# Second cross attention normalised after its value products, and the last block of the first mixture added by 0/1 products

### What is the reference?

```python
def _L0_ffn_ref(h, ...):                        # h: 1024 x 512
    logits = h @ router_weight.T + router_bias
    top_vals, top_idx = jax.lax.top_k(logits, 2)
    scores = zeros.at[arange(T)[:, None], top_idx].set(softmax(top_vals))
    gate, up = gate_up[..., ::2], gate_up[..., 1::2]     # h @ gate_up_proj[e] + bias[e]
    act = (clip(up, -7, 7) + 1.0) * (min(gate, 7) * sigmoid(1.702 * min(gate, 7)))
    expert_out = act @ down_proj[e] + down_proj_bias[e]
    return einsum('te,eth->th', scores, expert_out)

def _L1_xattn_ref(x, context, ...):             # 16 heads of 32
    q = rms_norm(linear(x, q_w, q_b), norm_q_w)
    k, v = rms_norm(linear(ctx_txt, ...)), linear(ctx_txt, v_w, v_b)
    k_img, v_img = rms_norm(linear(ctx_img, ...)), linear(ctx_img, v_img_w, v_img_b)
    probs = softmax(einsum('bqhd,bkhd->bhqk', q, k) / sqrt(32))
    return linear(attention(q, k, v) + attention(q, k_img, v_img), o_w, o_b)

x = x + _L0_ffn_ref(_layernorm(x), ...)
x = x + _L1_attn_ref(_layernorm(x), ...)
x = x + _L1_xattn_ref(_layernorm(x), ctx_2048, ...)
```

### What was edited?

First mixture: only blocks 0 to 13 are stored and gathered, and all eight gathers are issued by GpSimd once block 13 is stored. The result of block 14 stays in the core as a pair of parts; 0/1 matrices, made earlier by VectorE from the row places, pick its rows by products on TensorE, and VectorE adds them with a weight of their own. The weights of the two experts are computed earlier. The order of VectorE's work around the normalisation of A1 changes, and A1's filler products are cut from 8 to 3.

Second cross attention: the values get a 33rd column per head, of ones (masked for the tile that both parts share). The exponentials are transposed undivided, image and text sums go to separate columns of the accumulator, and after every four heads the result is turned back, divided, added and turned again. VectorE copies half of the transposed exponentials out of PSUM. The casts of the queries are all done before the first minima, and GpSimd's splitting of the weights waits for the last of them.

```diff
-        VB = sbuf("VB", [P, 9, 512])
+        VB = sbuf("VB", [P, 9 * NH * 33])
...
-        XD, YD = dram("f0_rows_in", (ROWS0, D)), dram("f0_rows_out", (ROWS0, D))
+        XD, YD = dram("f0_rows_in", (ROWS0, D)), dram("f0_rows_out", (LATE * P, D))
...
+        def f0_dve_late(v):
+            first = float(LATE * P)
+            v.wait_ge(*when("v_step", ("tw", 2)))
+            v.wait_ge(*when("spot_i", 0))
+            v.tensor_scalar(late_spot[:], spot_f[:], -first, None, ALU.add)
+            v.tensor_scalar(in_late[:, 0], spot_f[:], first, None, ALU.is_ge)
+            v.tensor_scalar(in_late[:, 1], spot_f[:], first - 1, None, ALU.min).then_inc(*mark("v_step", ("late", 0)))
+            v.wait_ge(*when("v_step", ("late", 0)))
+            v.tensor_copy(early_i, in_late[:, 1].rearrange("p k t -> p (k t)")).then_inc(*mark("v_step", ("early_i", 0)))
+            v.tensor_tensor(in_late[:, 0], in_late[:, 0], tw[:, 0:3:2, :], ALU.mult).then_inc(*mark("v_step", ("late", 1)))
+            v.wait_ge(*when("v_step", ("late", 1)))
+            v.wait_ge(*when("v_step", ("early_i", 0)))
+            v.tensor_tensor(tw[:, 0:3:2, :], tw[:, 0:3:2, :], in_late[:, 0], ALU.subtract)
+            v.tensor_tensor(tw[:, 1, :], in_late[:, 0, 0], in_late[:, 0, 1], ALU.add).then_inc(*mark("v_step", ("late", 2)))
+            picks_of = lambda t: LATE_PICKS[:, t * P:(t + 1) * P]
+            for k in range(2):
+                if k:
+                    v.wait_ge(*when("v_step", ("late", 3)))
+                for t in range(NT):
+                    at = late_spot[:, k, t:t + 1]
+                    if k:
+                        ins = v.scalar_tensor_tensor(out=picks_of(t), in0=STEPS_ROW, scalar=at, in1=picks_of(t),
+                                                     op0=ALU.is_equal, op1=ALU.add)
+                    else:
+                        ins = v.tensor_scalar(picks_of(t), STEPS_ROW, at, None, ALU.is_equal)
+                ins.then_inc(*mark("v_step", ("late_picks", 0) if k else ("late", 3)))
...
         def f0_pool_gather(pool, tiles):
 
             if 0 in tiles:
-                for b in (BLOCKS - 2, BLOCKS - 1):
+                pool.wait_ge(*when("v_step", ("early_i", 0)))
+                for c in (TEXT_JOBS - 2, TEXT_JOBS - 1):
+                    pool.wait_ge(*when(f"key_stored{c % 2}", c))
+                pool.wait_ge(*filled(("F0", "xT", BLOCKS - 2)))
+                for b in (LATE - 2, LATE - 1):
                     pool.wait_ge(*when(f"out_rows{b % 2}", b))
             for t in tiles:
                 for k in range(2):
                     n = k * NT + t
-                    pool.indirect_dma_start(QS[:, n, :].bitcast(F32), None, YD,
-                                            bass.IndirectOffsetOnAxis(ap=spot_i[:, n:n + 1], axis=0)).then_inc(
+                    pool.indirect_dma_start(EARLY[n], None, YD,
+                                            bass.IndirectOffsetOnAxis(ap=early_i[:, n:n + 1], axis=0)).then_inc(
                                                 *mark(f"rows_back{t}", k, 16))
...
+        def f0_pe_late_picks(pe):
+
+            pe.wait_ge(*when("v_step", ("late_picks", 0)))
+            turn(pe, ("F0", "E"), LATE_PICKS, ALLB)
+
+        def f0_pe_late(pe, t):
+
+            key = ("F0", "late", t)
+            ps = open_bank(pe, key, LATE_RING)
+            pe.wait_ge(*freed(("F0", "d", LATE)))
+            pe.wait_ge(*freed(("F0", "E")))
+            for hl in range(2):
+                ins = pe.matmul(ps, whole(1, 0)[:, t, :], whole(2 + LATE % 2, hl), start=hl == 0, stop=hl == 1)
+            ins.then_inc(*fills(key))
...
             x1_pe_context(pe, TEXT_JOBS, "k")
+            for t in range(NT):
+                f0_pe_late(pe, t)
             x1_pe_context(pe, TEXT_JOBS + 1, "k")
...
             x1_dve_rows(v, 4)
             f0_bias_lo(v)
+            f0_dve_weights(v)
+            f0_dve_late(v)
             x1_dve_normed(v, 4)
...
             split_lo(v, "X1ki")
-            x1_dve_rows(v, TEXT_JOBS)
-            split_lo(v, "A1kv")
-            x1_dve_rows(v, TEXT_JOBS + 1)
-            v.wait_ge(*when("tw_exp", 0))
-            v.tensor_scalar(tw[:, 2, :], tw[:, 1, :], 1.0, None, ALU.add).then_inc(*mark("v_step", ("tw", 0)))
-            v.wait_ge(*when("v_step", ("tw", 0)))
-            v.reciprocal(tw[:, 0, :], tw[:, 2, :]).then_inc(*mark("v_step", ("tw", 1)))
-            v.wait_ge(*when("v_step", ("tw", 1)))
-            v.tensor_tensor(tw[:, 2, :], tw[:, 1, :], tw[:, 0, :], ALU.mult).then_inc(*mark("v_step", ("tw", 2)))
-            v.wait_ge(*filled(("F0", "lg")))
-            v.tensor_reduce(EYES, ident[:, :].rearrange("p (b j) -> p j b", b=4), AX.X, ALU.add).then_inc(*mark("eyes", 0))
             for t in range(NT):
                 ins = v.tensor_scalar(SEL_EYE[:, t, :], ident[:], cs("sel", t), None, ALU.mult)
             ins.then_inc(*mark("sel_eye", 0))
-            split_lo(v, "A1q0")
+            split_lo(v, "A1kv")
+            f0_dve_late_lo(v, LATE)
+            x1_dve_rows(v, TEXT_JOBS)
+            a1_dve_late_add(v, 0)
+            f0_dve_back(v, 0)
+            a1_dve_norm(v, 0)
+            a1_dve_late_add(v, 1)
+            a1_dve_late_add(v, 3)
+            f0_dve_back(v, 1)
+            a1_dve_norm(v, 1)
+        def f0_dve_late_lo(v, b):
+            key = ("F0", "d", b)
+            v.wait_ge(*when("hi", key))
+            v.wait_ge(*filled(key))
+            v.tensor_tensor(whole(2 + b % 2, 1), grid(bank(key)), whole(2 + b % 2, 0).bitcast(F32), ALU.subtract).then_inc(
+                *frees(key))
...
             x1_act_square(act, 3)
+            act.wait_ge(*when("tw_gap", 0))
+            act.activation(tw[:, 1, :], tw[:, 0, :], ACT.Exp).then_inc(*mark("tw_exp", 0))
             f0_bias_hi(act)
...
+            f0_act_late_hi(act, LATE)
+            split_hi_act(act, "A1q0")
+            act.activation(SCR[:, 0, 15:16], ones[:, 0:1], ACT.Exp)
...
-            f0_pool_gather(pool, (0, 1, 2))
+            f0_pool_gather(pool, range(NT))
...
+            ln_lo(v, "A1", 0)
+            a1_dve_late_add(v, 2)
+            f0_dve_back(v, 2)
+            a1_dve_norm(v, 2)
+            ln_lo(v, "A1", 1)
+            f0_dve_back(v, 3)
+            a1_dve_norm(v, 3)
+            ln_lo(v, "A1", 2)
+            v.wait_ge(*filled(("F0", "E")))
+            v.tensor_reduce(EYES, ident[:, :].rearrange("p (b j) -> p j b", b=4), AX.X, ALU.add).then_inc(*mark("eyes", 0))
+            x1_dve_rows(v, TEXT_JOBS + 1)
             ln_lo(v, "A1", NT - 1)
+            split_lo(v, "A1q0")
...
+        STEPS1 = [(kt, kt, 0) for kt in range(SPLIT + 1)] + [(kt, kt + 1, 1) for kt in range(SPLIT, NC)]
+        STEPS_A, STEPS_B = range(0, 5), range(5, len(STEPS1))
...
         def x1_pe_turns(pe, h):
-            pe.wait_ge(*when("x1_probs", h))
+            for part in range(2):
+                pe.wait_ge(*freed(("X1", "s", h, part)))
             for j in range(2):
                 turn(pe, ("X1", "pT", h, j), x1_probs(h)[:, j * 512:(j + 1) * 512], PT_RING2)
...
-        def x1_pe_values(pe, first):
-            key = ("X1", "acc")
-            if first == 0:
-                open_bank(pe, key, (6,))
-            for h in (first, first + 1):
+        def x1_pe_values(pe, p, steps):
+            m, half = divmod(p, 2)
+            key = ("X1", "acc", m)
+            if 0 in steps:
+                if half == 0:
+                    open_bank(pe, key, (6,))
+                if p == 0:
+                    pe.wait_ge(*when("x1_ones", 0))
+                for h in (2 * p, 2 * p + 1):
+                    for j in range(2):
+                        pe.wait_ge(*freed(("X1", "pT", h, j)))
+            for n in steps:
+                kt, tile, part = STEPS1[n]
+                cols = slice(256 * half + P * part, 256 * half + P * part + P)
                 for j in range(2):
-                    pe.wait_ge(*freed(("X1", "pT", h, j)))
-            steps = [(kt, 0) for kt in range(SPLIT + 1)] + [(kt, 1) for kt in range(SPLIT, NC)]
-            for n, (kt, part) in enumerate(steps):
-                for h in (first, first + 1):
-                    m, i = divmod(h, 4)
-                    ins = pe.matmul(bank(key)[32 * i:32 * i + 32, m * P:(m + 1) * P], VB[:, kt + part, h * 32:(h + 1) * 32],
-                                    x1_turned(h, kt // 4)[:, kt % 4 * P:(kt % 4 + 1) * P],
-                                    start=n == 0, stop=n == len(steps) - 1)
-            ins.then_inc(*mark("x1_pv", first // 2))
+                    ins = pe.matmul(bank(key)[64 * j:64 * j + 33, cols], V2[:, tile, 2 * p + j, :],
+                                    x1_turned(2 * p + j, kt // 4)[:, kt % 4 * P:(kt % 4 + 1) * P],
+                                    start=n in (0, SPLIT + 1), stop=n in (SPLIT, len(STEPS1) - 1))
+            if len(STEPS1) - 1 in steps:
+                ins.then_inc(*mark("x1_pv", p))
+        def x1_pe_back(pe, m):
+            key = ("X1", "back", m)
```

(206 more changed lines are left out.)

43 lines of the change are left out of this document (13 added, 30 removed).

### What did one profiled run look like?

How to read it: one execution, slowest core, us unless ns; L and a number is a source line. 1 busy time by engine, 2 the same in 40 slices (tenths; PEclk the granted TensorE clock), 3 DMA queues, 4 the chain that set the end, 5 groups by cost and what they waited for, 6 DMA issues and landing times.

```text
span 735.2 us, 9394 instructions; the slowest of 8 cores (719.9 to 735.2 us)
## 1 busy us (share of the span) xinstructions
PE 643.4 (88%) x3240; PEld 485.9 (66%) x3240; DVE 525.9 (72%) x822; ACT 357.3 (49%) x553; POOL 182.8 (25%) x139
## 2 busy tenths in 40 slices
PE   6967988999999886969999999967887894969998
PEld 3855544678878665758888888746764371657676
DVE  6794566457367777468988989867767659795494
ACT  5021565712215142357777777733447503756472
POOL 5752113223052117000013343045000007070000
PEclk9987998999999999777888888987978896999999
DMA  7367788221140335699998898836221193650742
GB/s 206 115 198 233 189 244 244 62 86 31 56 144 16 128 92 199 214 317 324 312 327 331 316 301 310 281 122 217 108 58 57 31 256 115 179 166 2 285 144 72
DMA packets 51302, 130.25 MB, mean 177 GB/s; under 512 B 6632, under 2 KB 26632, under 8 KB 41784
## 3 DMA queue, kind: packets, MB, share of 16 engines
q1 hardware_dynamic: 44792, 99.51, 43.3%
q0 software_dynamic: 4304, 26.22, 10.4%
q10 hardware_dynamic: 2160, 3.93, 1.4%
HBM read 110.84 MB, written 18.61 MB: 176 GB/s over the span
## 4 chain that ended last, share of the span: by engine, by line
PE 57%; issue 13%; DVE 11%; DMA 7%; POOL 6%; ACT 4%; SPq 2%; POOLq 0%; ACTq 0%; DVEq 0%
PE PSUM L449 40%; PE PSUM L466 4%; DMA RAW<-weights_in 3%; PE PSUM L780 2%; DMA QS<-MR 2%; POOL f_rows_in L1408 2%; PE PSUM L746 2%; PE PSUM L2187 2%; POOL QS L1419 1%; DVE WR L424 1%; DMA KS<-k_hl 1%; PE PSUM L768 1%; PE PSUM L960 1%; PE PSUM L1491 1%; DVE XT L2470 1%
## 5 line engine op out<-in xcount | busy, mean ns | idle before, releaser
L449 PE MATMUL PSUM<-WR,XT 128*128 128x512 f32 (+1 forms) x744 | 192.9, 415 | 9.0 <-DVE XT L476 8.3
L449 PEld LDWEIGHTS PSUM<-WR,XT 128*128 128x128 f32 x744 | 149.4, 208 | 39.6 <-issue 10.3
L449 PE MATMUL PSUM<-WR,SRC 128*128 128x512 f32 x336 | 82.6, 399 | 0.0
L438 POOL TENSOR_TENSOR WR<-RAW,WR 128x2048 fp32r<-128x2048 f32 (+1 forms) x18 | 57.8, 3225 | 65.5 <-DVE WR L424 65.3
L449 PEld LDWEIGHTS PSUM<-WR,SRC 128*128 128x128 f32 x336 | 62.8, 191 | 13.5 <-issue 1.0
L466 PE MATMUL PSUM<-ident,PB 128*128 128x128 f32 x296 | 46.6, 293 | 22.9 <-DVE PB L2518 6.5
L466 PEld LDWEIGHTS PSUM<-ident,PB 128*128 128x128 f32 x296 | 36.3, 149 | 34.2 <-DVE PB L2518 8.6
L829 DVE TENSOR_REDUCE nmx<-PSUM 128x1 f32<-128x384 f32 (+3 forms) x48 | 28.1, 598 | 31.3 <-PE PSUM L747 30.7
L471 ACT ACTIVATE XT<-PSUM 128x512 fp32r<-128x512 f32 x49 | 28.3, 598 | 45.2 <-PE PSUM L466 44.3
L438 DVE TENSOR_TENSOR WR<-RAW,WR 128x2048 fp32r<-128x2048 f32 (+1 forms) x24 | 48.8, 2051 | 0.5 <-ACT WR L431 0.5
L449 PE MATMUL PSUM<-KS,XT 128*128 128x512 f32 x168 | 45.0, 422 | 0.0
(11 more groups left out here) (313 smaller groups left out, 1312.0 us busy)
## 6 DMA issues: line engine op xcount, KB each, us to landing
RAW<-weights_in SPq DMA_DIRECT2D x35, 1024.0 KB, 7.7
Q<-weights_in SPq DMA_DIRECT2D x6, 1024.0 KB
AO<-weights_in SPq DMA_DIRECT2D x5, 1024.0 KB, 7.1
CT<-ctxT_in SPq DMA_DIRECT2D x17, 256.0 KB, 4.4
ROW<-weights_in SPq DMA_DIRECT2D x4, 1024.0 KB, 8.0
f_rows_in<-idle_rows SPq DMA_DIRECT2D x2, 1920.0 KB, 11.7
QS<-f_rows_in SPq DMA_DIRECT2D x15, 256.0 KB, 8.7
f_rows_out<-PB ACTq DMA_DIRECT2D x15, 256.0 KB
```

The lines of the kernel that those rows point to most:

```text
L438: eng.tensor_tensor(dst, raw_place(chunk)[1][:, :, cols], hi, ALU.subtract).then_inc(*split_mark(lo_sem(chunk), chunk, part))
L449: ins = pe.matmul(dst, lhs(l, kb), rhs(r, kb), start=first and kb == 0 and n == 0, stop=last and kb == blocks - 1 and n == 2)
```

### What were the times without the change?

| | before |
|---|---|
| time, median of 3 runs | 741.04 us (738.74 to 743.82) |
| the profiled execution's own time | 737.08 us |
| span of its slowest core (core 4) | 735.2 us |
| TensorE busy | 643.4 us (88%) |
| VectorE busy | 525.9 us (72%) |
| ScalarE busy | 357.3 us (49%) |
| GpSimd busy | 182.8 us (25%) |
| chain that ended last, by engine | TensorE 57%, issue 13%, VectorE 11%, DMA 7%, GpSimd 6% |

### What happened to the run time?

The edit saved 3.4% of the run time.

The changed kernel takes 715.95 us (711.9 to 716.51, 4 runs) where the kernel before took 739.89 us beside it (737.07 to 743.82, 4 runs). The ratio is 0.9662, with a 95% interval of 0.962 to 0.9704: 3.4% faster.

The account below looks back on a forecast made before the run. It took chains across engines, with TensorE partly idle, to bound both stretches. From 741 us, -8 (lead-in) -6 (loop) +1 (turning back) +2 (tail) -5 (mixture's end) +1 (mixture's lead-in) = -15 gave 726 us, range 716 to 735.

Parts of the forecast that it names:

- the loop's gain: Second cross attention's loop: without the scalings beside splits (5.42 us a head, 0.88 without) it runs at TensorE's pace, 6 us less.
- the turning back: Second cross attention's loop: turning the sums back costs TensorE about 1 us more.
- the cap: Loop: TensorE busy 13.72 of 20 us in the disturbed stretch, so at most 6.3 us can be got back there.
- The lead-in: Ahead of the second cross attention's loop: four query casts fall from 11.60 to about 1.7 us; 8 us less in all.
- ScalarE's own casts: Lead-in to the second cross attention: after the change these set part of the start, limiting the gain to 8 us.
- The tail: After the second cross attention's last value products: copy, turn, divide and turn again cost about 2 us more.
- The mixture's end: End of first mixture: gathers start some 7 us earlier, VectorE's adds and normalisations then bound it; 5 us less.
- the mixture's lead-in: Ahead of the first mixture: exponentials and 0/1 matrices cost about 1 us more.
- The way to a slower kernel: Second cross attention: 33-column value products double, some 17 us; VectorE's copies slowed, 8 us more; 751 us; slower: chance 0.04.

### Why was the prediction wrong in size and right in direction?

The forecast was 726 us, 15 us less than before; the kernel became 24 us faster, and its 715.95 us lie just under the range of 716 to 735 us.

**The main cause.** In the second cross attention of the kernel before, VectorE's query casts and its scalings of the exponentials, which read and write SBUF, stood still while GpSimd split coming weights (a cast and a subtraction of 128 x 2048). With the kernel before unchanged but for splits cut to 8 columns, the time fell from 736.83 to 716.55 us, a ratio of 0.9747; the cross attention's part of the change alone gives 0.9751. The stretch from the first query cast to the last value product went from 72.6 to 52.8 us in the one, and to 51.2 us in the whole change. The prediction named this mechanism and was right in it, also in that VectorE's work that reads PSUM is not held up: beside a split of 4.55 us a copy of 128 x 512 out of PSUM took 0.69 us.

That is also what the Trainium skill's page "SBUF — State Buffer", section "SBUF: two separate sides", states: the port pair that VectorE and GpSimd share is an exclusive lock held for a whole instruction, and whoever comes second is blocked fully; on VectorE's side it names work with two SBUF inputs, or in a mode that uses both ports, as what takes that pair. The trace agrees: a sum of two SBUF tensors that takes 0.29 us alone took 4.21 us and ended 0.16 us after GpSimd's subtraction of 4.51 us did. In which mode the casts and the scalings ran, which have one SBUF input each, no run here shows.

**The step that failed: the loop's gain, capped at 6 us (5 with the turning back).** The prediction took TensorE's busy time in a disturbed stretch of 20 us, 13.72 us, as what its products need there, and so allowed at most 6.3 us. From the first to the last value product the loop became 9.4 us shorter on the median core (48.6 to 39.2). Of this 6.6 us are idle time of TensorE (8.6 to 2.0), about what the cap allowed; the rest is busy time, which fell from 40.2 to 37.2 us although there are ten products more. The prediction held that part to be fixed. In the kernel before with splits cut to 8 columns the same 417 products were busy for 36.1 us, at a granted clock of 1.00 where it had been 0.89 to 0.96. So the loop with its waits held some 4 us of busy time that the same products do not need without them.

By counts of products the cap would have been nearer: 132 products in the 20 disturbed us, at the 182 products in 16 us of the quiet stretch, are 11.6 us, which leaves 8.4 us to be had, or 7.4 with the turning back. This is an estimate, as the two stretches do not hold the same mix of products. The prediction also read the core whose loop was the shortest of the eight (46.2 us, where the others took 48.2 to 49.2); from it to the slowest core of the changed kernel (38.8) the gain is 7.4 us.

**The lead-in, sized at 8 us, gave 12.** From the first query cast to the first value product it went from 24.0 us (6.8 and 17.2) to 12.0 us (1.1 and 10.9). VectorE's six query casts alone fell from 12.47 us (11.60 and 0.87) to 2.63 us on the slowest cores, 9.8 us less. The prediction charged the last two of them as 0.9 us of new work ahead of the loop, but they had stood ahead of the loop before as well. It took off another 1 us for ScalarE's own casts, which do not set the first scores: these start 1.1 us after VectorE's first cast, while ScalarE's casts go on until 3.15 us after it. The other 2 us were not measured apart; in this stretch the granted clock rose from 0.71 or 0.72 to 1.00, and the scalings are gone. With the scalings kept and the splits cut to 8 columns it took 12.8 us, so the scalings are the smaller part. In the changed kernel without the wait on GpSimd the six casts took 12.51 us again, and the kernel took 727.72 us.

**The tail, sized at 2 us more, cost 1.2.** From the last value product to the end the median core needs 58.7 us instead of 57.5. The cores lie between 55.9 and 58.3 us before and between 57.1 and 60.3 after, so the size is not sharp.

**The mixture's end, sized at 5 us less and 1 us more in the lead-in.** Its stage became 3.7 us shorter, and the mixture's part alone made the kernel 3.4 us faster (732.18 beside 735.62 us, ratio 0.9955). So 4 us net were nearly right. The first gather starts 7.3 us earlier against the last product on the median core, as forecast (some 7), and the last tile is centred 4.9 us earlier (27.1 to 22.2 us after that product; 27.3 to 23.3 on the slowest cores), for VectorE's adds and normalisations then follow one another. The cost of 1 us in the mixture's lead-in could not be told from the cores' spread.

**The way to a slower kernel did not come.** It had the value products lose their overlap with 33 columns. The 36 products for two heads took 2.16 us with 32 columns, in the first line, and the same with 33, in the second:

```profile
633.10 2.16 PE L2429 MATMUL PSUM<-PB,VB 128*32 128x128 f32 x36
...
654.09 2.16 PE L2545 MATMUL PSUM<-X,VB 128*33 128x128 f32 x36
```

In most of the changed kernel's loop they come in two parts, of 1.29 and 1.07 us. The second half of this rival had VectorE's copies held up by the splits, which the 0.69 us above refutes.

In sum: 12 us in the lead-in, 9.4 in the loop and 3.7 at the mixture's end, less 1.2 in the tail, are 23.9 us, and the medians of the time differ by 23.9 us. This match is chance. The stages that the change was not meant to shorten were 5.0 us longer in the same two profiled executions (1.2 ahead of the mixture, 3.0 in it, 0.8 between the second self attention and the cross attention), which leaves 18.9 us, and the two executions themselves differ by 20.6 us (737.08 and 716.49).

### What carries over to other kernels?

Where GpSimd handles large SBUF tensors beside VectorE, look in the timeline for VectorE instructions that take several times their usual duration and end just after GpSimd's: each holds up whatever waits for it, and cutting the work of GpSimd to a few columns measures the cost in one run. The remedy has two halves: give VectorE work that reads PSUM in that stretch (or none), and hold GpSimd's work back until the unavoidable SBUF work is done. Here the second half alone gained nothing (738.46 beside 736.83 us), the first alone shortened the stretch by 7.5 us, and both together by 21.4. To bound what TensorE can give back, compare what the same kind of products take in a quiet and in a disturbed stretch; busy time in a stretch full of waits overstates what they need.

### What did the runs show that was not expected?

Holding the splits back alone, a plausible small fix, was worth nothing (738.46 beside 736.83 us). The prediction has no word on it, and it was foreseen only when that run was planned: the splits then fell beside the scalings, which took 5.82 and 6.43 us for one head instead of 0.88.

A wait for VectorE cost twice here, for TensorE's products were slower after it. On the slowest core before, the granted clock was 0.91 of full speed in the disturbed stretch of the loop; over the whole loop it was 0.89 to 0.96 before, by core, 1.00 on every core with the splits cut to 8 columns, and 0.96 to 1.00 in the changed kernel. With the splits only held back it was 0.71 for 13 us, so TensorE spent part of them at the lower of its two levels (1.2 and 2.4 GHz): two score products took 0.70 us ahead of a wait of 4.61 us, and 1.20 us after it. In the loop this second part can be read as the 4 us of busy time that went with the splits; what it is worth in the whole time was not measured apart.
